# Node chain: order of GpSimd's work within a round (variance factors, index loads, store of representatives)

## The edit

In a round of GpSimd, `factors` of both halves now stand first. The load of the next indices stands between `factors` and `results` in place of ahead of `factors`. In the gathering rounds the wait for the ten gathers and the store into `REP` leave the end of the round; they stand between `factors` and `results` of the next round, ahead of the load of indices, and the wait for that store stands behind `results`. The last store stands behind the loop. No operation is added or taken away.

```diff
-                def tail_(i):
+                def tail_(i, between=None):
                     factors(i, 0)
                     factors(i, 1)
+                    if between:
+                        between()
                     results(i)
...
                 with pool.Fori(1, scatter_steps) as i:
-                    ids_load(i)
-                    tail_(i - 1)
+                    tail_(i - 1, lambda: ids_load(i))
                     scatters(i)
...
                 def sources_of(t, value):
 
-                    pool.dma_start(asked[:, :], src[:, bass.ds(FIND * t, FIND), 0]).then_inc(asked_in, 16)
-                    tail_(value)
+                    def ask():
+                        if not isinstance(t, int):
+                            apart(pool, found_in, 16 * FIND * t, passed)
+                            pool.dma_start(d["REP"][:, bass.ds(FIND * (t - 1), FIND)], found[:, :]).then_inc(found_out, 16)
+                        pool.dma_start(asked[:, :], src[:, bass.ds(FIND * t, FIND), 0]).then_inc(asked_in, 16)
+
+                    tail_(value, ask)
+                    if not isinstance(t, int):
+                        apart(pool, found_out, 16 * t, passed)
                     apart(pool, asked_in, 16 * t + 16, passed)
                     for r in range(FIND):
                         pool.indirect_dma_start(found[:, r:r + 1], None, d["slot"],
                                                 bass.IndirectOffsetOnAxis(ap=asked[:, r:r + 1], axis=0),
                                                 bounds_check=top, oob_is_err=False).then_inc(found_in, 16)
-                    apart(pool, found_in, 16 * FIND * t + 16 * FIND, passed)
-                    pool.dma_start(d["REP"][:, bass.ds(FIND * t, FIND)], found[:, :]).then_inc(found_out, 16)
 
                 sources_of(0, scatter_steps - 1)
                 with pool.Fori(1, find_steps) as t:
-                    apart(pool, found_out, 16 * t, passed)
                     sources_of(t, t + (scatter_steps - 1))
+                apart(pool, found_in, 16 * FIND * find_steps, passed)
+                pool.dma_start(d["REP"][:, FIND * (find_steps - 1):FIND * find_steps], found[:, :]).then_inc(found_out, 16)
```

## The program it belongs to

```python
def _layernorm(x, axis=-1, eps=1e-05):
    m = jnp.mean(x, axis=axis, keepdims=True)
    v = jnp.var(x, axis=axis, keepdims=True)
    return (x - m) / jnp.sqrt(v + eps)

out_s = xs @ Ws * (a / np.sqrt(xs.shape[1]))[:, None]
out_v = jnp.einsum('nuc,uw->nwc', xv, Wv) * (a / np.sqrt(xv.shape[1]))[:, None, None]
```

## Where the time went without the edit

| | us |
| --- | --- |
| time, median of 3 runs (lowest to highest) | 6338.74 (6338.52 to 6343.51) |
| the profiled execution's own time | 6361.66 |
| its span | 6360.1 |
| TensorE busy in the span | 5049.9 |
| VectorE busy | 4831.9 |
| GpSimd busy | 3261.7 |
| ScalarE busy | 2977.1 |

### Its profile

One profiled execution on the slowest core, in us unless ns is written; L12 is line 12 of the kernel. 1 busy time (PEld: TensorE's weight loads), 2 busy tenths in 40 slices (PEclk: granted clock), 3 DMA queues, 4 the chain that ended last, 5 costly groups with the idle time before them and its releaser, 6 DMA issues. The chain is left out here.

```text
span 6360.1 us, 143116 instructions
## 1 busy us (share of the span) xinstructions
PE 5049.9 (79%) x35130; PEld 4596.7 (72%) x35130; DVE 4831.9 (76%) x18856; ACT 2977.1 (47%) x8911; POOL 3261.7 (51%) x4777
## 2 busy tenths in 40 slices
PE   1999999998977858888845558888878888687876
PEld 0888998888855648888835557877767777677776
DVE  2778887777746549999979978788768888677776
ACT  0667776666656657777721223233222332233343
POOL 1567777777543347777712233333333333267776
PEclk9999999999989989999977679999989999899998
DMA  2333332222246653333316643333333333333333
GB/s 61 71 80 83 88 87 75 75 75 75 75 112 159 165 138 81 80 78 79 79 51 147 149 119 81 76 82 77 78 70 80 83 81 80 70 80 84 86 87 68
DMA packets 994774, 563.71 MB, mean 89 GB/s; under 512 B 459101, under 2 KB 984043, under 8 KB 994574
## 3 DMA queue, kind: packets, MB, share of 16 engines
q1 hardware_dynamic: 904596, 488.09, 30.4%
q0 software_dynamic: 75680, 58.03, 5.0%
q10 hardware_dynamic: 14400, 16.49, 0.7%
HBM read 371.20 MB, written 235.84 MB: 95 GB/s over the span
## 5 line engine op out<-in xcount | busy, mean ns | idle before, releaser
L2354 POOL DMA_INDIRECT l_xs<-D,l_slot x600 | 616.7, 1028 | 277.0 <-issue 229.2
L1059 ACT ACTIVATE nodes_tm<-nodes_b_t 128x384 f32<-128x384 f32 x1176 | 573.9, 488 | 291.7 <-PE nodes_b_t L1132 243.4
L1148 PE MATMUL nodes_b_y<-cw_node_mid,nodes_tm 128*128 128x320 f32 x1568 | 566.8, 444 | 85.3 <-DVE nodes_u L1000 61.1
L2150 POOL TENSOR_SCALAR l_n_ve<-l_n_mv 128x4 f32<-128x4 f32 x150 | 36.0, 240 | 1034.6 <-DVE l_n_mv L2141 1027.2
L1010 DVE BATCH_NORM_STATS2 nodes_st<-nodes_u 128x6 f32<-128x160 f32 x1568 | 413.0, 314 | 143.1 <-POOL nodes_dev L854 143.1
L2566 ACT ACTIVATE l_we<-l_bank 128x384 f32<-128x384 f32 x200 | 98.2, 491 | 809.3 <-PE l_bank L2626 809.3
L2681 PE MATMUL l_bank<-w_o_m,l_g 128*128 128x161 f32 x2400 | 381.9, 308 | 0.0
L2655 PE MATMUL l_bank<-l_eq,l_mid 128*128 128x128 f32 x2400 | 303.4, 280 | 91.6 <-DVE l_g L2514 52.7
L2514 DVE SCALAR_TENSOR_TENSOR l_g<-l_ind,l_g,l_bank 128x128 f32<-128x128 f32 x1200 | 345.3, 343 | 27.4 <-PE l_bank L2655 4.8
L2655 PEld LDWEIGHTS l_bank<-l_eq,l_mid 128*128 128x128 f32 x2400 | 279.2, 191 | 118.1 <-issue 118.1
L1000 DVE SCALAR_TENSOR_TENSOR nodes_u<-nodes_b_y,nodes_attr,nodes_xc 128x160 f32<-128x160 f32 x784 | 260.3, 374 | 136.0 <-PE nodes_b_y L1154 125.2
(11 more groups left out here) (472 smaller groups left out, 18971.0 us busy)
## 6 DMA issues: line engine op xcount, KB each, us to landing
nodes_xin<-in_xp SPq DMA_DIRECT2D x392, 160.0 KB
out_x<-nodes_res SPq DMA_DIRECT2D x392, 160.0 KB, 1.8
l_xd<-D SPq DMA_DIRECT2D x300, 163.0 KB, 2.8
B<-sources_x SPq DMA_DIRECT2D x300, 160.0 KB, 2.6
l_xs<-B SPq DMA_DIRECT2D x300, 160.0 KB
l_row<-dst_row SPq DMA_DIRECT2D x300, 128.5 KB, 3.2
D<-l_xo SPq DMA_DIRECT2D x200, 163.0 KB
D<-upd_x SPq DMA_DIRECT2D x100, 163.0 KB, 3.4
```

Source lines behind the costliest of these rows:

```text
L1059: act.activation(tm[b][:, :], b_t[b % SLOTS][:, 0:3 * P], ACT.Copy).then_inc(turned_out[b], 1)
L1148: pe.matmul(b_y[s], shared, mid[l][:, :], start=True, stop=False)
L2354: pool.indirect_dma_start(xs[b][:, k, :], None, d[f"D{l}"], bass.IndirectOffsetOnAxis(ap=slot[b][:, k:k + 1], axis=0), bounds_check=top, o ...
```

## Timing with the edit

The edit saved 1.8% of the run time.

| | before | after |
| --- | --- | --- |
| time, median (lowest to highest), us | 6338.74 (6327.96 to 6343.51) | 6223.75 (6222.42 to 6232.24) |
| the profiled execution's own time, us | 6361.66 | 6232.24 |
| its span, us | 6360.1 | 6230.7 |
| GpSimd busy, us | 3261.7 | 3256.3 |
| TensorE busy, us | 5049.9 | 5049.0 |

The ratio of after to before is 0.9822, with a 95% interval of 0.9811 to 0.9833: 115 us less, with the same work. (The profiled execution of before took 23 us more than the median of its runs, so the two spans lie 129 us apart; of these, 121 us lie in the node chain, up to the start of its last factors.)

The account below looks back on a forecast made before the run. GpSimd, waiting for its own transfers, was taken to pace the node chain's rounds with index traffic. Scattering 30 plus gathering 79 made 109 us off, taken as 105: 6234 us, between 6220 and 6268.

Parts of the forecast that it names:

- GpSimd sets the pace wherever it has index traffic.: Node chain: GpSimd never waits for statistics there, only its own transfers; scattering rounds last 31.9 us, gathering rounds 35.3 us.
- The floor is 30.56 us, the pace of the last rounds, which have no index traffic.: Last rounds: GpSimd idles 10.59 us for VectorE's statistics; the 30.56 us period limits what a shorter GpSimd round can bring.
- The scattering rounds give 30 us.: 23 scattering rounds: scatter waits of 4.1 us hide behind factors; 31.9 to 30.6 us each, 30 us in all.
- The gathering rounds fall to 31.4 us, GpSimd's own length without the waits, and give 79 us.: Gathering rounds: gather waits (43.7 us) and store waits (35.5 us) hide; 35.3 to 31.4 us each, all 79 us back.
- GpSimd, now denser, may slow VectorE a little: Allowance on the whole sum: 109 us off taken as 105, giving 6234 us.
- If the waits don't hide, they hold back the results and it gets slower.: Rival: waits delay `results`, ScalarE's copies and TensorE; 1 us more in each of 43 rounds, 6382 us; chance of slower 0.02.

## Looking back

### Why the prediction was right

The cause of the measured 115 us: GpSimd's list of work, with the waits for its own transfers in it, was the longest loop of the node chain in the 44 rounds that carry index traffic, 32.0 us on average in a scattering and 35.3 us in a gathering round, where the other engines need 30.6 us. The change put other work in front of those waits, so that the transfers had landed when GpSimd came to them. All these rounds now run at TensorE's 30.6 us. With the store's wait of 1.95 us put back into the gathering rounds, and the factors still first, the kernel took 6270 us against 6224: it is the length of the loop, not the place of the factors, that decides.

Point by point:

- "GpSimd sets the pace wherever it has index traffic." Right. VectorE had waited 138.8 + 35.2 us for GpSimd to read its statistics, and waits 2.2 us in all of the node chain after; TensorE was busy for 644.76 of 706 us in the gathering rounds, and for all 621 of 621 us after.
- "The floor is 30.56 us, the pace of the last rounds, which have no index traffic." Right. The changed kernel's gathering rounds are 30.59 us apart, and with 2.7 us of GpSimd's work in each round left out they were still 30.59 us apart. TensorE has no gap in them; that it is TensorE which sets this floor was read from that and not tested by changing its work.
- "The scattering rounds give 30 us." Right: 32 us in the two traces; with this half of the change alone the kernel took 6315 us against 6341, 26 us less (17 to 35).
- "The gathering rounds fall to 31.4 us, GpSimd's own length without the waits, and give 79 us." This is the term that was mis-sized. (The subtraction itself slipped too: 35.3 less the 4.0 us of waits is 31.3, not 31.4.) They fell to 30.59 us and gave 89.5 us; with this half alone the kernel took 6249 us against 6341, 92 us less (79 to 100). The other work on GpSimd was taken as fixed, but it depends on what VectorE does meanwhile. GpSimd's own list fell to 30.4 us, the period less some 0.2 us in which it waits for ScalarE's squares. Of the 0.9 us between 31.3 and 30.4, 0.6 us is the run of eight multiplications by the factors, which took 5.88 us before and takes 5.31 us after, and 0.2 us is a wait, right ahead of them, for the power operation that ends the factors (4.7 us in 20 rounds), which the index work now covers.
- "GpSimd, now denser, may slow VectorE a little", for which 109 us were rounded down to 105. It came out the other way: the two got in each other's way less. The stages of the traces give 32 + 89.5 = 122 us in place of 30 + 79 = 109; the medians of the whole program give 115, in place of the 105 that was left after rounding down. That 115 lies so near 109 is in part luck: the node chain did 12 us better than 109, and 7 of these do not show in the medians; no run shows where they went.
- "If the waits don't hide, they hold back the results and it gets slower." It didn't happen. A scattering round's waits for the scatters, up to 8.1 us long, went behind 11 us of factors, and GpSimd shows no wait over 0.3 us for a transfer in any of these rounds. Only the very last gathers, with no round behind them, still show one wait of 4.1 us, and GpSimd makes that up in the last rounds, where it has over 10 us to spare.

The same error of size came back in the two experiments that made GpSimd's round longer. With the store's wait put back 30 us were expected, and the kernel took 46 more, 44 of them in the node chain of the trace. With one power (128x8 values, 1.63 us) more on GpSimd in every round 30 us were expected, and it took 53 more, 40 of them in the node chain. There the gathering rounds are paced by GpSimd again, and the eight multiplications take 6.00 and 6.15 us.

### What to carry to other kernels

When an engine that issues transfers is the longest loop, take out of its loop the waits for its own transfers before touching its work: put the work that others wait for, or any work, between the issue and the wait. To first order the gain per round is the smaller of the wait and the distance to the next slowest engine's period, and a stretch of the same loop without the transfers shows that period ready to read. Here 1.4 us came back in a scattering round, where the wait was 4.1 us and the distance 1.4; in a gathering round 4.7 us came back where the waits were 4.0 us, as the rest of the list got shorter too. An operation's length read in one arrangement is not fixed when the arrangement moves it against another engine's work.

### What the runs showed of the hardware that was not expected

GpSimd's multiplications of SBUF rows (128x160, eight in a run) and VectorE's subtractions of the mean (128x320, from two SBUF tiles, four in a run) are slower when they meet. Here are both engines' timelines in a gathering round before, where they met: start us, length us.

```profile
1074.32 1.82 DVE L980 TENSOR_TENSOR nodes_xc<-nodes_xin,nodes_mean 128x320 f32<-128x320 f32 x4
```

```profile
1069.81 5.88 POOL L883 TENSOR_SCALAR nodes_res<-nodes_u,nodes_rs 128x160 f32<-128x160 f32 x8 [0.24 <-POOL nodes_rs L876]
```

After, the multiplications are over at 1060.9 us and the subtractions start at 1062.69:

```profile
1062.69 1.70 DVE L987 TENSOR_TENSOR nodes_xc<-nodes_xin,nodes_mean 128x320 f32<-128x320 f32 x4
```

```profile
1055.57 5.31 POOL L883 TENSOR_SCALAR nodes_res<-nodes_u,nodes_rs 128x160 f32<-128x160 f32 x8
```

With the store's wait put back the four subtractions (1.95 us) lay inside the multiplications (6.00 us), and with one power more as well (2.26 and 6.15 us). It holds round by round: in the traces of before, after and the four experiments that keep all eight multiplications, the run of eight took 5.66 to 6.23 us in each of the 125 rounds in which more than 1 us of it lay beside these subtractions, and 5.31 to 5.35 us in each of the other 169. Before, one gathering round is among the latter:

```profile
1035.31 5.32 POOL L883 TENSOR_SCALAR nodes_res<-nodes_u,nodes_rs 128x160 f32<-128x160 f32 x8 [0.24 <-POOL nodes_rs L876]
```

In the 5.31 us of the changed kernel VectorE worked, with pauses of 0.28 us, on other operations, bn_stats on SBUF and multiply-adds that read one input from PSUM, and they did not slow GpSimd: in the last round of all, with VectorE idle, the run also took 5.31 us. The four subtractions took 1.82 to 2.26 us in the rounds shown, against 1.70 us apart. No run changed the subtraction alone. The coincidence agrees with the Trainium skill, "GPSIMD Engine Reference", section "1. Specifications", by which GpSimd shares its SBUF interfaces with VectorE and contends with VectorE instructions that have two SBUF inputs.

TensorE's granted clock was 0.97 of full speed over the gathering rounds before, where it waited 61 us for VectorE and ScalarE (53.2 + 8.0), so in part of them it was at the lower of its two levels, 1.2 GHz in place of 2.4; after, with TensorE busy throughout, it was 1.00. By the Trainium skill, "TensorE: Matmul & The Clock Gate", section "Part 1: The HAM clock gate (the "warmup" mystery)", activity is what releases the throttle; the trace agrees. As GpSimd set the pace of those rounds, it probably cost nothing; no run here separates it.
